# The first layer's output product of a CIN tower in column tiles: four tiles of 32 columns for each chunk in place of one of 128

**Profiler page.** How to read it: one execution, slowest core, us unless ns; L and a number is a source line. 1 busy time by engine, 2 the same in 40 slices (tenths; PEclk the granted TensorE clock), 3 DMA queues, 4 the chain that set the end, 5 groups by cost and what they waited for, 6 DMA issues and landing times.

```text
span 2737.3 us, 103244 instructions
## 1 busy us (share of the span) xinstructions
PE 2573.4 (94%) x42248; PEld 2053.0 (75%) x42248; DVE 2189.8 (80%) x2178; ACT 1678.2 (61%) x2240; POOL 2041.7 (75%) x1220
## 2 busy tenths in 40 slices
PE   0659999999999999999999999999999999999989
PEld 0547777777777878878888888778788888888866
DVE  1458888878888888888888888878888888888852
ACT  1436666666666666666666666666666666666641
POOL 6757888867778888877778888877777777777730
PEclk9889999999999999999999999999999999999989
DMA  3142222222222222232222222223222222222243
GB/s 94 29 129 53 58 54 58 54 72 55 57 63 72 73 70 76 69 87 73 70 72 73 72 73 72 68 63 96 69 73 69 74 66 75 66 76 66 76 119 93
DMA packets 204747, 196.78 MB, mean 72 GB/s; under 512 B 52746, under 2 KB 201706, under 8 KB 204667
## 3 DMA queue, kind: packets, MB, share of 16 engines
q1 hardware_dynamic: 197114, 186.38, 25.3%
q0 software_dynamic: 7168, 9.03, 1.8%
q10 hardware_dynamic: 384, 0.26, 0.1%
HBM read 141.22 MB, written 61.77 MB: 74 GB/s over the span
## 4 chain that ended last, share of the span: by engine, by line
PE 89%; POOL 3%; DVE 2%; DMA 2%; issue 1%; SPq 1%; ACT 1%; ACTq 0%; DVEq 0%; POOLq 0%
PE pO L898 21%; PE pF L873 19%; PE pSX L854 13%; PE pSX L921 13%; PE pF L825 7%; PE pR L909 4%; PE pSX L926 3%; PE pO L886 3%; PE pO L815 2%; DVE rec L524 2%; POOL ex L371 1%; PE pF L838 1%; PE pO L1061 1%; POOL x L416 1%; POOL x L413 1%
## 5 line engine op out<-in xcount | busy, mean ns | idle before, releaser
L685 ACT ACTIVATE ex<-pF 128x1600 f32<-128x1600 f32 x640 | 965.4, 1508 | 704.5 <-PE pF L873 704.5
L539 DVE TENSOR_TENSOR ex<-ex,pR 128x2000 f32<-128x2000 f32 x512 | 1121.5, 2231 | 115.1 <-PE pR L909 86.5
L408 POOL TENSOR_TENSOR pair<-ex 128x1600 f32<-128x1600 f32 x128 | 459.9, 3593 | 306.9 <-ACT ex L685 306.9
L873 PE MATMUL pF<-xphi,wphi 32*128 32x200 f32 x10240 | 617.3, 355 | 36.3 <-ACT ex L685 35.3
L898 PE MATMUL pO<-cw_sb,x0T 124*128 124x200 f32 (+1 forms) x3328 | 635.0, 342 | 1.3 <-ACT x0T L672 1.3
L898 PEld LDWEIGHTS pO<-cw_sb,x0T 124*128 124x128 f32 (+1 forms) x3328 | 556.6, 191 | 62.4 <-issue 60.3
L873 PEld LDWEIGHTS pF<-xphi,wphi 32*128 32x128 f32 x10240 | 418.9, 185 | 176.2 <-issue 102.0
L423 POOL TENSOR_TENSOR x<-abc 128x1600 f32<-128x1600 f32 x128 | 368.6, 2880 | 173.9 <-PE pF L825 173.8
L416 POOL TENSOR_TENSOR x<-x,abc 128x1600 f32<-128x1600 f32 x128 | 464.2, 3626 | 10.0
L921 PE MATMUL pSX<-ex,vsel 128*32 128x200 f32 x8192 | 447.7, 337 | 0.0
L524 DVE RECIPROCAL rec<-pSX 128x200 f32<-128x200 f32 x128 | 180.2, 1408 | 244.8 <-PE pSX L854 244.8
(11 more groups left out here) (102 smaller groups left out, 2346.6 us busy)
## 6 DMA issues: line engine op xcount, KB each, us to landing
rec_bc<-r_rows SPq DMA_DIRECT2D x254, 200.0 KB
c_rows<-c SPq DMA_DIRECT2D x256, 100.0 KB
u<-c_rows SPq DMA_DIRECT2D x128, 200.0 KB, 2.4
cwq<-cw_b SPq DMA_DIRECT2D x96, 195.3 KB
x_scratch<-xsum SPq DMA_DIRECT2D x126, 125.0 KB, 3.5
xq<-x_scratch SPq DMA_DIRECT2D x96, 125.0 KB
r_rows<-rec SPq DMA_DIRECT2D x127, 50.0 KB, 1.9
e_rows<-ekf SPq DMA_DIRECT2D x8, 640.0 KB, 3.9
```

The source lines that it names most:

```text
L408: pool.tensor_tensor(pair[:], ex[:, u, :, 0, :], ex[:, u, :, 1, :], ALU.add).then_inc(s["pair_made"], 1)
L539: dve.tensor_tensor(ex[:, u, b, :, :], ex[:, u, b, :, :], pR[:, b % 2, 0:KH * G].unsqueeze(1).to_broadcast([P, Q, KH * G]), ALU.mult).then ...
L685: nc.scalar.activation(ex[:, u, :, r, :], pF[:, :, 0:KH * G], ACT.Exp).then_inc(s["exp_made"], 1)
L873: ins = pe.matmul(pF[:, b, h * G:(h + 1) * G], wphi[K * b:K * b + K, u, n:n + P], xphi[K * b:K * b + K, u, h * G:(h + 1) * G], start=True, ...
```

**Timings so far.**

| what | value |
|---|---|
| median of 3 runs | 2735.87 us (2735.61 to 2737.35) |
| profiled execution, its own time | 2739.15 us |
| span in the profile | 2737.3 us, 103244 instructions |
| TensorE busy (matmul) | 2573.4 us, 94%, x42248 |
| TensorE weight loads | 2053.0 us, 75%, x42248 |
| VectorE / ScalarE / GpSimd busy | 80% / 61% / 75% |
| from 1200 to 1600 us: TensorE, VectorE busy | 400.00 us, 345.51 us |
| from 2000 to 2400 us: TensorE, VectorE busy | 400.00 us, 348.47 us |
| granted TensorE clock, mean | 0.986 of full speed (1.00 in both stretches) |
| chain that ended last | TensorE 89%; L898 21%, L873 19%, L854 13%, L921 13% |

**Task.**

```python
B, F0, K = (256, 40, 32)          # the kernel's batch is 512
CIN_SIZE = [200, 200]
for wq, wk, wv, cw in params:     # two layers
    x0_wk = inputs * wk
    x0_wv = inputs * wv
    xi_wq = res * wq
    phi = jnp.einsum('bfk,bgk->bkfg', x0_wk, xi_wq)
    alpha = jax.nn.softmax(phi, axis=2)
    x = alpha * jnp.transpose(x0_wv, (0, 2, 1))[:, :, :, None]
    x = x.reshape(Bb, Kk, -1)
    out = jnp.einsum('bkc,cj->bjk', x, cw[0])
    outs.append(out)
    res = out
cat = jnp.concatenate(outs, axis=1).sum(axis=-1)
...
h = jnp.maximum(h @ W_top1 + b_top1, 0.0)
h = jnp.maximum(h @ W_top2 + b_top2, 0.0)
y = h @ W_top3
```

**Patch.** For each chunk, the one product with 128 stationary columns is given as four products with 32 stationary columns each, one for each of the four samples, into the 32 partitions of `pO` that belong to the sample. Operands, streamed columns (200), order of chunks, waits and signals stay.

```diff
--- before.py
+++ after.py
@@ -895,8 +895,10 @@
                         pe.wait_ge(s["z1_added"], t - 2 - LAG + 2)
                 for ch in GROUPS[g]:
                     n = min(ROWS0, C0 - ch * ROWS0)
-                    ins = pe.matmul(pO[:, 0:G], x0T[0:n, ch, :], cw0_sb[0:n, ch, :],
-                                    start=(ch == 0), stop=(ch == NCH - 1))
+                    for b in range(NB):
+                        cols = slice(K * b, K * b + K)
+                        ins = pe.matmul(pO[cols, 0:G], x0T[0:n, ch, cols], cw0_sb[0:n, ch, :],
+                                        start=(ch == 0), stop=(ch == NCH - 1), skip_group_check=True)
                 if g == 1:
                     ins.then_inc(s["out0_made"], 1)
```

**Outcome.** Slower: a run takes 1.6% more time than it did.

The changed kernel takes 2780.89 us (median of 4 runs, 2775.28 to 2782.2) against 2736.14 us before: a ratio of 1.0159, with a 95% interval of 1.0141 to 1.0177. It is 45 us slower where 17 us faster was forecast. The profiled execution took 2780.72 us, with a span of 2778.9 us.

A forecast was written before the change was run, and what follows sets the result against it. The prediction took TensorE to set the pace from 400 to 2600 us; about 0.14 us a turn saved in switches, times some 120 turns, made 17 us, so 2719 us, range 2700 to 2739 us.

The forecast's parts named there:

- Four column tiles run beside each other: In the changed product on TensorE, four 32-column tiles work in parallel, so a chunk's pitch stays near 0.33 us.
- The switch to the row-tiled product: After each run of the changed product, the switch to the next saves 0.06 to 0.08 us, about 0.14 us a turn.
- The fourfold instructions of a chunk: On TensorE, four times the instructions per chunk cost nothing, as other column-tiled rows take 0.335 us for a group.
- The strongest way to a slower result: Instruction fetch no longer catches up; a group takes 0.36 us instead of 0.335, giving 2761 us; chance of slower 0.14.

**Why the prediction was wrong.**

The forecast was 2719 us, 17 us faster. The measured time is 2780.89 us against 2736.14, 45 us slower.

**The main cause.** The change makes the TensorE code of each loop longer, 1671 instructions instead of 1359, and where such a body touches eight of the blocks of 256 instructions (16.4 KB) in which code is fetched, every jump back fetches it anew. Two of the seven loops lie so. Their ten jump instructions last 3.5 to 4.5 us each instead of 0.21 to 0.24, and behind eight of the ten the granted clock is halved for 3.4 or 6.8 us: 5.3 us for each jump, 53 us in all, against 11 us that the rest of the span gained, 8 of them inside the loops. Moving the same code by 112 instructions made 21 stalls of the ten and the time 2843.88 us; laying it out so that no body touches eight blocks, with empty instructions and with four of the loops joined into two, took all of them away and gave 2733.42 us. The product in column tiles was the same in all three.

**Four column tiles run beside each other, and a chunk's pitch (the time from one chunk to the next) does not move.** Right. The pitch was forecast from other column-tiled products of the kernel at 0.33 us for a chunk, and the runs of seven and six chunks differ by 0.33 us after the change.

**The switch to the row-tiled product becomes shorter by 0.14 us a turn.** Right in kind: 2.57 to 2.50 us and 2.23 to 2.17 us, 0.13 us. But the step from there to the end was mis-sized. An undisturbed iteration of two turns went from 39.29 to 39.13 us, 0.08 us a turn (0.11 in the first two loops), in part because the small product and the transposes right behind a jump back took 0.06 us more (0.42 for 0.38, 1.47 for 1.45). That is 8 us inside the loops, where 17 were forecast. With only the seven chunks of a turn's first run in column tiles the kernel took 2728.61 us, a ratio of 0.997 (0.996 to 0.998), and its loops took 2364.2 us instead of 2371.6: the gain is real.

**The fourfold instructions of a chunk cost nothing, since other rows hold the same rate.** This is the step that failed. The rate of issue did hold: the 56 matmul records of a run pass in 2.50 us. The rows that the prediction took its price from showed how fast instructions are issued once they are on the chip. They could not show how many may stay there between two iterations, and that is what the change exceeded: seven blocks stayed, eight did not. A loop body of the kernel before has 1359 instructions, at most seven blocks at any position, and never met the limit; moved by the same 112 instructions, that kernel showed no stall (2732.61 us, 55 packets).

**The strongest way to a slower result**, by the prediction, was a longer instruction stream, with 0.36 us for each group of four tiles and 2761 us. It named the right stream, with a chance of 0.14 for slower, and had its form wrong: no group became slower. The cost came whole at ten jumps back, and a threshold like that can't be priced by a rate. The count of instructions in a loop's body, and the 55 packets of the queue (each fetched once), were on hand before and were not put together.

What stays open: whether the eighth block fails because the fetch runs a block ahead of the loop's end is an inference from the nine packets in each stalled iteration; no run here tests it. The block borders were placed by a number fitted to the changed kernel's own stalls (59 instructions ahead of the program's), and its second and third loops lie within three instructions of a border. With the same number, the kernel shifted by 112 instructions was forecast, and it came out loop by loop. Why the clock fell behind eight of the ten stalls and not behind the other two is open too.

**What to carry to other kernels.**

Before a change that multiplies instructions inside a loop, count the instructions of the loop's body on that engine: for TensorE here a body on seven blocks of 256 jumped back in 0.21 to 0.24 us, one on eight cost 5.3 to 5.6 us at every jump. By this count a body of at most 1537 instructions (7 x 256 - 255) is safe wherever it lies; above that its position decides, so that any edit ahead of the loop, even one in code that costs nothing, can move the time by per cents. The signs in a profile are instruction packets that exceed the length of the program, and a wait put down to issue ahead of the first product of a body.

**What the runs showed of the hardware.**

- 112 empty instructions, given where TensorE is idle anyway, made the changed kernel 63 us slower (2780.89 to 2843.88 us), and the kernel before not at all.
- A jump back over 1671 TensorE instructions with seven blocks touched shows no instruction packet; with eight, nine packets of 16.4 KB come in each iteration.
- The jump instruction of a loop lasts 0.21 to 0.24 us where the body stays on the chip, and 3.5 to 4.7 us where it is fetched again (31 jumps in two kernels).
- Of the 31 stalls of 3.1 to 4.3 us in these two kernels, 29 were followed by a granted clock of 0.5, for 3.4 us at 24 of them and for 6.8 us at five; behind two the clock stayed at 1.0.
- 94 empty instructions in a row (`drain`) cost a wait of 7.2 us on TensorE's path, 0.08 us each, and the granted clock behind them was 0.5 for 13.65 us.
- Four column tiles of 32 columns with 124 rows need 0.33 us for 200 streamed float32 columns, the same as one tile of 128 columns.
